# Attention and experts on one core: the first memsets, the value-bias product and the warming products in another order

### What does this kernel compute?

```python
# x: (32, 256, 128); 16 heads of 8; 8 experts of inner size 512
def sandwich(x):
    x = x + layernorm(attn(layernorm(x)))
    return x + layernorm(ffn(layernorm(x)))

def attn(x):
    h = x + positional_encoding
    q, k, v = h @ Wq + bq, h @ Wk + bk, h @ Wv + bv        # 16 heads
    out = softmax(q @ k.T / sqrt(8)) @ v                   # per batch and head, 256 x 256
    out = out @ Wo + bo
    return layernorm(h + out) * gamma + beta

def ffn(x):     # each expert takes the 64 tokens of a batch that want it most
    gating, idx = top_k(softmax(x @ gate_w.T), 64)
    h = silu(x[idx] @ w_gate.T) * (x[idx] @ w_up.T)
    return scatter_add(gating * (h @ w_down.T), idx)
```

### What was edited?

GpSimd clears nm_part, writes the two iotas and clears vst (the values) ahead of its steps, where they stood in step -4. The second half of the block tile qks is cleared by VectorE in step -4 instead of GpSimd. The value-bias product moves from ahead of TensorE's steps into step -3, behind the first transposes of h, and into another PSUM bank (ps_av); VectorE's part of it moves from step -4 to step -3. In GpSimd's list the last bf16 part of the queries and keys comes before the copies of the bias. The ten products in one block at the start of step 0 become two in each slot of steps -2 and -1, 32 in all, written to ps_st[1].

```diff
--- before.py
+++ after.py
@@ -27,7 +27,7 @@
 NB4 = 4
 LOOP0, NLOOP = 4, 5
 FIRST, LAST = -5, B + 2
-WARM_STEP, WARM = 0, 10
+WARM_STEPS, WARM = (-2, -1), 2
 GB = 8
 NG = B // GB
 M = E // 2
@@ -381,15 +381,12 @@
                         pool.affine_select(out=m[:], in_=m[:], compare_op=ALU.not_equal, fill=1.0, base=0,
                                            pattern=[[-1, P]], channel_multiplier=1).then_inc(consts, 1)
 
-                    def zeros():
-
-                        pool.memset(vst[:], 0.0).then_inc(v_done, 1)
-                        pool.memset(qks[:, 2:].bitcast(F32), 0.0).then_inc(zero_done, 1)
-                        pool.memset(nm_part[:], 0.0).then_inc(consts, 1)
-                        pool.iota(iota[:], pattern=[[1, S]], base=0, channel_multiplier=0,
-                                  allow_small_or_imprecise_dtypes=True).then_inc(consts, 1)
-                        pool.iota(batch_row[:], pattern=[[S, B], [0, M]], base=0, channel_multiplier=0,
-                                  allow_small_or_imprecise_dtypes=True).then_inc(consts, 1)
+                    pool.memset(nm_part[:], 0.0).then_inc(consts, 1)
+                    pool.iota(iota[:], pattern=[[1, S]], base=0, channel_multiplier=0,
+                              allow_small_or_imprecise_dtypes=True).then_inc(consts, 1)
+                    pool.iota(batch_row[:], pattern=[[S, B], [0, M]], base=0, channel_multiplier=0,
+                              allow_small_or_imprecise_dtypes=True).then_inc(consts, 1)
+                    pool.memset(vst[:], 0.0).then_inc(v_done, 1)
 
                     def rsqrt(n, b, c):
 
@@ -473,8 +470,11 @@
                                 pool.wait_ge(qk_done, nth(b4, c4, 1, -1))
                             pool.tensor_tensor(out=h[:, c4 % 2], in0=xn1[:], in1=pe_sb[:], op=ALU.add
                                                ).then_inc(h_done, 1)
-                        if on(q, c, -4):
-                            zeros()
+                        if live(b3, c3):
+
+                            pool.wait_ge(part1_done, nth(b3, c3, 1, 1))
+                            pool.tensor_tensor(out=qk_part[:, c3 % 2, 4:0:-3], in0=qk_rest[:], in1=qk_part[:, c3 % 2, 2:4], op=ALU.subtract
+                                               ).then_inc(part2_done, 1)
                         if on(q, c, -3):
                             pool.wait_ge(consts, 8)
                             pool.wait_ge(rest_loaded, 16 * NREST)
@@ -482,11 +482,6 @@
                             for t in range(ST):
                                 pool.tensor_copy(bvos[:, t], bvo[:]).then_inc(bvos_done, 1)
                             pool.wait_ge(bvos_done, ST)
-                        if live(b3, c3):
-
-                            pool.wait_ge(part1_done, nth(b3, c3, 1, 1))
-                            pool.tensor_tensor(out=qk_part[:, c3 % 2, 4:0:-3], in0=qk_rest[:], in1=qk_part[:, c3 % 2, 2:4], op=ALU.subtract
-                                               ).then_inc(part2_done, 1)
                         if live(b3, c3):
 
                             if has_prior(b3, c3, 4):
@@ -643,7 +638,7 @@
                         dve.wait_ge(rest_loaded, 16 * NREST)
                         dve.tensor_copy(bv_wide[:], bv_col[:].broadcast_to([P, D])).then_inc(bvo_done, 1)
                         dve.wait_ge(bvo_ps, 1)
-                        dve.tensor_tensor(out=bvo[:], in0=misc[:, 0:D], in1=bo_sb[:], op=ALU.add).then_inc(bvo_done, 1)
+                        dve.tensor_tensor(out=bvo[:], in0=ps_av[:, 0, 0:D], in1=bo_sb[:], op=ALU.add).then_inc(bvo_done, 1)
 
                     def ones():
                         dve.wait_ge(v_done, 1)
@@ -704,9 +699,11 @@
                                 norm_aggr(0, b4, c4)
                             if k == 2 and on(q, c, -4):
                                 turn_weights()
+                                for n in range(2, NB4):
+                                    dve.memset(qks[:, n].bitcast(F32), 0.0).then_inc(zero_done, 1)
+                                ones()
+                            if k == 2 and on(q, c, -3):
                                 value_bias()
-                            if k == 3 and on(q, c, -4):
-                                ones()
                             if k == 2 and live(b2, c2):
                                 dve.wait_ge(bet_done, nth(b2, c2, 2, 2))
                                 norm_stats(2, b2, c2, z2b)
@@ -768,11 +765,6 @@
                 @block.tensor
                 def _(pe):
                     pe.wait_ge(consts, 5)
-                    pe.wait_ge(rest_loaded, 16 * NREST)
-                    pe.wait_ge(bvo_done, 1)
-                    nc.tensor.matmul(misc[:, 0:D], bv_wide[:], wo_sb[:], start=True, stop=True).then_inc(bvo_ps, 1)
-                    pe.wait_ge(bvo_done, 2)
-                    pe.wait_ge(turned, 2)
                     pe.wait_ge(picker_done, 2)
 
                     def heads(u):
@@ -842,14 +834,11 @@
                         b2, c2 = batch(q, c, -2)
                         b3, c3 = batch(q, c, 3)
                         br, cr = batch(q, c, -3)
-                        if isinstance(q, int) and 4 * q + c == WARM_STEP:
-
-
-                            free(q, c, "hT")
-                            for n in range(WARM):
-                                nc.tensor.matmul(misc[:, 0:P], ident[:], ident[:], start=True, stop=True)
                         for u in range(8):
                             row_slot(q, c, u)
+                            if isinstance(q, int) and 4 * q + c in WARM_STEPS:
+                                for n in range(WARM):
+                                    nc.tensor.matmul(ps_st[1][:, 0, 0:P], ident[:], ident[:], start=True, stop=True)
                             if u == 5 and live(bm, cm):
                                 if on(q, c, -1):
                                     pe.wait_ge(consts, 7)
@@ -870,6 +859,11 @@
                                 for t in range(ST):
                                     last = nc.tensor.transpose(misc[:, t * P:(t + 1) * P], h[:, c3 % 2, t], ident[:])
                                 last.then_inc(misc_full, 1)
+                            if u == 0 and on(q, c, -3):
+                                pe.wait_ge(rest_loaded, 16 * NREST)
+                                pe.wait_ge(bvo_done, 1)
+                                nc.tensor.matmul(ps_av[:, 0, 0:D], bv_wide[:], wo_sb[:], start=True, stop=True).then_inc(bvo_ps, 1)
+                                pe.wait_ge(turned, 2)
                             if u == 1 and live(b3, c3):
                                 free(q, c, "QK")
                                 for n, w in enumerate((wq_by, wk_by)):
```

### What did one profiled run look like?

The page is one execution under the profiler, slowest core; times in us unless marked ns, Lnnn a source line. Parts: engine busy times, 40 slices in busy tenths (PEclk is TensorE's granted clock), DMA queues, the critical chain, the costliest instruction groups (busy, mean ns, idle before and its releaser), DMA issues. The chain is left out here.

```text
span 985.5 us, 26124 instructions
## 1 busy us (share of the span) xinstructions
PE 876.8 (89%) x9246; PEld 575.2 (58%) x9246; DVE 701.1 (71%) x1501; ACT 587.9 (60%) x1068; POOL 613.6 (62%) x1137
## 2 busy tenths in 40 slices
PE   1489999999999999999999625999998999999892
PEld 1245555555555555555554314778887787788782
DVE  5458998889888998988888733765646474647344
ACT  1347888888888888888887423433353445334423
POOL 5434777777777777777764447465357737863527
PEclk9999999999999999999999856999999999999996
DMA  1323423323232332334341102111012102111102
GB/s 40 82 74 109 117 72 100 80 81 87 73 105 66 95 80 80 95 92 130 104 123 56 49 22 53 50 33 33 12 55 68 42 21 80 52 33 50 49 1 65
DMA packets 96530, 66.72 MB, mean 68 GB/s; under 512 B 9280, under 2 KB 92352, under 8 KB 96448
## 3 DMA queue, kind: packets, MB, share of 16 engines
q1 hardware_dynamic: 84528, 50.62, 18.9%
q0 software_dynamic: 4096, 8.40, 3.2%
q10 hardware_dynamic: 7824, 6.63, 2.3%
HBM read 27.86 MB, written 12.58 MB: 41 GB/s over the span
## 5 line engine op out<-in xcount | busy, mean ns | idle before, releaser
L690 DVE TENSOR_REDUCE nm<-ps_s 128x4 f32<-128x1024 f32 x256 | 312.3, 1220 | 60.2 <-PE ps_s L814 57.1
L524 ACT ACTIVATE probs<-ps_st 128x1024 f32<-128x1024 f32 x256 | 261.8, 1023 | 24.8 <-PE ps_st L801 22.9
L829 PE MATMUL ps_av<-probs,vst 128*32 128x256 f32 x2048 | 164.2, 392 | 0.9 <-ACT o_aug L546 0.6
L796 PE MATMUL ps_st<-qks 64*128 64x256 bf16 x1024 | 129.0, 276 | 0.0
L801 PE MATMUL ps_st<-nmT,picker 64*128 64x256 bf16 x1024 | 126.3, 270 | 0.0
L1355 PE MATMUL ps_d<-wd_sb,hid 128*64 128x128 f32 x1408 | 115.3, 273 | 0.9 <-DVE hid L1285 0.9
L814 PE MATMUL ps_s<-qks 64*128 64x256 bf16 x1024 | 102.0, 278 | 15.4 <-DVE nm L690 13.8
L1355 PEld LDWEIGHTS ps_d<-wd_sb,hid 128*64 128x64 f32 x1408 | 111.4, 137 | 4.8 <-issue 3.2
L1186 ACT ACTIVATE silu<-ps_g 128x512 f32<-128x512 f32 x128 | 76.3, 596 | 60.2 <-PE ps_g L1344 58.0
L1285 DVE TENSOR_TENSOR hid<-silu,ps_u 128x512 f32<-128x512 f32 x88 | 60.2, 685 | 68.4 <-PE ps_u L1344 34.8
L406 POOL TENSOR_TENSOR rstd<-veps,neghalf 128x2 f32<-128x2 f32 x128 | 91.0, 711 | 5.3
(11 more groups left out here) (171 smaller groups left out, 1862.2 us busy)
## 6 DMA issues: line engine op xcount, KB each, us to landing
qks<-qk_part SPq DMA_DIRECT2D x192, 128.0 KB, 2.4
x_in<-x SPq DMA_DIRECT2D x32, 128.0 KB, 2.1
x_res<-x SPq DMA_DIRECT2D x32, 128.0 KB, 2.3
x_scratch<-x SPq DMA_DIRECT2D x32, 128.0 KB, 1.9
xn_scratch<-xn SPq DMA_DIRECT2D x32, 128.0 KB, 1.8
wu_sb<-x_scratch SPq DMA_DIRECT2D x32, 128.0 KB, 2.2
out<-wu_sb SPq DMA_DIRECT2D x32, 128.0 KB, 1.9
wg_sb<-wg ACTq DMA_DIRECT2D x8, 256.0 KB, 3.1
```

Source lines behind the costliest of these rows:

```text
L524: nc.scalar.activation(probs[:, u % 4], ps_st[u % 2][:], ACT.Exp, scale=SCALE).then_inc(exp_done, 1)
L690: dve.tensor_reduce(out=heads2[:, :, pair:pair + 2], in_=ps_s[:], axis=AX.X, op=ALU.max, negate=True).then_inc(max_done, 1)
L796: nc.tensor.matmul(ps_st[u % 2][:, g], ks[rows, c, i, kt * P:(kt + 1) * P], qs[rows, c, i, :], start=True, stop=False)
L829: last = nc.tensor.matmul(ps_av[32 * g:32 * g + 32, f], vst[:, c, kt, HH * f + i], probs[:, u % 4, g], start=(s2 == 0 and kt == 0), stop=( ...
```

### What were the times without the change?

| | |
|---|---|
| median of three runs | 987.15 us (986.69 to 988.11) |
| time of the profiled execution | 987.37 us |
| its span on the core | 985.5 us |
| TensorE busy | 876.8 us (89%) |
| VectorE busy | 701.1 us (71%) |
| ScalarE busy | 587.9 us (60%) |
| GpSimd busy | 613.6 us (62%) |

### What was expected?

Until the attention pipeline is full, one chain of dependent work was taken to bound the kernel. An earlier start (5.5 us) plus the removed warming block (5.1) made 10.6 us, giving 976.5 us, range 971.5 to 981.5.

### Did it help?

The edit saved 1.6% of the run time.

The changed kernel takes 971.67 us (median of 4 runs, 971.23 to 972.07), the kernel before 986.92 us (986.62 to 988.11) beside it: 0.9843 of the time, 95% interval 0.983 to 0.9857. That is 15.25 us less, where 10.6 were forecast. The profiled execution took 971.23 us.

A forecast was written before the change was run, and what follows sets the result against it.

The forecast's parts named there:

- earlier start: Start of the pipeline: transposing h before the bias product and moving the memsets off bv_wide's copy saves 5.5 us.
- the block of warming products taken away: Before the first attention step: the block of twenty warming records goes with its short wait, 5.1 us saved.
- the spread products: Two products per slot of two steps fit mostly in TensorE's 1.33 us pauses; cost and gain together counted as nothing.
- the query product 6.9 us earlier: Pipeline start: bv_wide copied at about 12.3 us, first query/key product at 13.1 instead of 19.97.
- VectorE's own memset at 3.37 us: Pipeline start: if this second memset waits behind GpSimd's 3.51 us memset, about 3 us of the gain are lost.
- longer slots: Slots of spread products that also hold a projection or transposes grow, costing 3.4 us if products stay slow.
- about 2 us back: Plain scores and projections: if products turn fast early, they give back about 2 us.
- The strongest case against: First attention step runs slow, some 13 us more, with only 9 us saved: 994 us; slower given 0.03.

### Why the forecast had the direction right and the size too small

The forecast was 10.6 us less: 5.5 from an earlier start, 5.1 from the block of warming products taken away, and nothing for the spread products, whose cost and use were taken to cancel. Measured were 15.25 us. The largest part of them is the earlier start: with the start changed and the old warming kept, the kernel took 979.83 us against 987.40, and the main cause of that is a copy of VectorE that no longer waits for GpSimd's memsets. The main cause of the difference from the forecast is the last term: the spread products were worth 3.5 us, because TensorE turned fast ahead of the first plain score and stayed fast. The start gave 1.5 to 2 us more than forecast. (TensorE works at one of two rates here: a plain score takes 0.61 us at the slow one and 0.39 at the fast one.)

The parts are read at one point of the traces, the start of the query product in step 0, the first step with attention. It came 15.34 us earlier (49.03 against 64.37 us), and in every later step of the attention the lead was 15.34 to 15.40.

**The earlier start, 6.96 us; forecast 5.5.** In the kernel before, VectorE's 128x128 copy bv_wide began at 10.56 us and took 6.96 us, to the end of GpSimd's two memsets of 3.51 us each, and TensorE did nothing until the product with it was read. The copy's length and the gain are both 6.96 us by chance. Moving each alone showed that the memsets were the larger part and TensorE's order the smaller. With the memsets moved alone the first query product began at 13.56 us instead of 19.97, the first plain score 4.48 us earlier, and the kernel took 982.85 us against 987.40. With the order alone the query product began at 18.23, the first plain score 2.46 us earlier, and the kernel took 984.33 against 987.24. With both, and the old block of warming kept, the first plain score came 6.93 us earlier and the kernel took 979.83 against 987.40.

With the copy given to ScalarE, the memsets unmoved, it took 0.30 us instead of 6.96 and the kernel 983.52 us against 987.24, so what waits is VectorE's access beside GpSimd, not the copy's input. The Trainium skill has this in "SBUF — State Buffer", section "Who interferes with whom": copies and casts of VectorE can enter modes that take a port pair shared with GpSimd, whoever issues first holds it for the whole instruction, and the other blocks, while ScalarE waits on no one. The traces agree, with 6.96 us on VectorE and 0.30 on ScalarE; and they go further, for the waiting copy was not served between the two memsets.

The prediction expected the query product 6.9 us earlier and charged 1.4 of it, about half of a 3 us loss, for VectorE's own memset at 3.37 us waiting behind GpSimd's memset, now at 2.74. That memset took 1.76 us, as before. What waited was the cast of picker, 1.56 us instead of 0.70, and the first h came 0.74 us later, which was the whole loss. The rest was foreseen to within a microsecond: bv_wide at 12.89 us where the prediction had 12.3, the query product at 13.79 where it had 13.1, so 6.18 us earlier. Another 0.78 us, for which the prediction had no term, came between that and the first plain score (24.92 against 31.88 us, in the run without warming products). The rows show 0.53 us of it: the two bias copies no longer stand ahead of the last bf16 part in GpSimd's list. With the memsets alone the first plain score came at 27.40, because without the new order VectorE's memsets delay the second batch's statistics and with them GpSimd's list.

**The block taken away, 4.88 us; forecast 5.1.** With no warming at all, the way from the first plain score to step 0 was 23.65 us (24.92 to 48.57) instead of 28.81 (31.88 to 60.69), 5.16 less. The first work of step 0, without a block ahead of it, took 3.96 us, 0.28 longer than in the kernel before. This term was right in its mechanism and close in size. Its exact worth hangs on where in the block or behind it TensorE turns fast. With the old block put back into the changed kernel, the first work of step 0 took only 3.14 us, and taking that block away was worth 4.36 us at the same point (4.54 in the medians); the start then counts 7.48 (7.57).

**The spread products, 3.50 us gained; forecast 0.** This is the step that failed. The prediction set 3.4 us of longer slots, if the products stay slow, against about 2 us back if they turn fast, and took nothing for both. In the changed kernel the first did not happen, and the second was too small. With no warming products at all the kernel took 975.29 us, 11.84 us early at the same point; with them 971.67 and 15.34. TensorE turned fast between 23.79 and 25.43 us, after it had worked without a pause worth the name from 20.75 us: transposes, warming, projections, warming. It was then fast for all twelve plain scores, which came 1.72 us apart instead of 1.93, and for the projections between them (20.56 us from the first of them to step 0 instead of 23.65, 3.09 less), and for the start of step 0 (3.04 us instead of 3.96, 0.92 less). Their cost was 0.51 us, where they stood ahead of the first plain score; 3.09 + 0.92 - 0.51 = 3.50. Between two plain scores there was a pause of 1.33 us, enough for two products at either rate. The three parts give 6.96 + 4.88 + 3.50 = 15.34 us.

The strongest case against, a first attention step at the slow rate for 13 us more if the scattered products did not bring the fast one, was wrong also in its own condition: with neither form of warming, TensorE turned fast within step 0, and the query product there came 3.96 us after the step's start.

The Trainium skill says in "TensorE: Matmul & The Clock Gate", Part 1, that the slow clock is the default and that activity releases it. The traces agree: the plain score took 0.61 us after a start with pauses and 0.39 after dense work.

What stays open is how sure the fast rate is, so there is luck in the 3.50 us. With the spread warming alone, in place of the block, on the kernel before, the kernel took 979.99 us against 987.40. The profiled execution fell back to a granted clock of 0.51 for 6.5 us in the middle of the spread products, and 7.26 us were gained at the same point. While the rate was slow, a slot with the value projection took 2.55 us instead of 1.93, so the longer slots that the prediction feared do come then. In all, this kernel took 25.14 us from its first plain score to that point, the changed kernel 23.60. TensorE had been busy for 2.08 of the 3.40 us before it fell. The changed kernel stayed fast from 28 to 32 us with 2.63 of 4.00 us busy. What decides between the two was not tried; the four runs of the changed kernel lie within 0.84 us of each other.

### What carries over to other kernels?

Look in the timeline for a VectorE copy or cast that takes many times its usual duration, and for what GpSimd does beside it. Here it helped to put the clearing of a large tile before VectorE's copies, and giving the copy to ScalarE helped too; the early memset then held up a cast for 0.86 us, so look for what stands beside its new place.

In this kernel warming products were worth more in the pauses that TensorE had anyway, ahead of a chain in which each score waits for the one before, than in a block in front of the dense work. The block cost its full length, 5.1 us, and gave back under one. One execution in which TensorE fell back to the slow rate among the spread products shows that the gain is not certain.

When an edit joins several moves, charge each a term of its own at both rates of TensorE and weigh the two, rather than let a possible gain and a possible loss cancel.

### What was not expected of the hardware?

- A VectorE copy that waits for GpSimd's memset is not let in between two memsets: it waited 6.96 us through both in the kernel before, and 2.87 us, to the same end, when it was issued at 14.66 us during the second.
- Memsets of VectorE and GpSimd do not hold each other up: VectorE's of 128x2048 took 1.76 us alone and 1.76 beside GpSimd's of 128x4096, which took 3.50 beside it and 3.51 without it.
- The profile's granted clock reads 1.00 through the whole slow beginning (0 to 62 us in the kernel before), though the plain scores there take 0.61 us, just as long as in the stretch whose granted clock was 0.51 (half of 2.4 GHz, the level of 1.2), against 0.39 at the fast rate. In these traces the duration of a known product tells the level of the clock in the beginning; the column does not.
- Ten warming products in one block, in front of the same work, did not bring the fast rate at the same point: it came up to 1.8 us into step 0 in the kernel before, as step 0 began with the block put back onto the new start, and before the end of the block with the order alone. The first work of step 0 took 3.68 us in the first case and 3.14 in the second.
